# A cross-attention and expert kernel: a load's wait moved to its reader, and first-iteration work placed in other slots

## The chip, the core and the metric

The kernel runs on one core of a Trainium2 chip. The core has a matrix engine (PE), a vector engine (DVE), a scalar engine (ACT), a general engine (POOL) and a queue engine (SP) that issues the loads. Each works through its own list of instructions in order and waits on semaphores for the others. The metric is the device time of one execution in microseconds (us); times are medians of several executions.

## What is computed

The input `x` has 16 batches of 256 tokens by 256 values. A causal cross-attention over `ctx` of the same shape is added to it, and then an expert layer that picks 64 of 4096 experts per token (8 heads, the best 8 of 8 x 8 sums of key similarities each).

```
x = x + attention(layernorm(x), ctx, ctx, wq, wk, wv)
z = rmsnorm(layernorm(x)) * norm_w
sim1, sim2 = (z @ ffn_wq.T per head) . keys      # 64 similarities on each side
fs, fi = top8(top8(sim1) + top8(sim2))           # per head
hidden = gelu(z . expert_down[fi]) * relu(fs)
x = x + sum(hidden * expert_up[fi])
```

## The kernel before

One iteration stands for one batch, and the stages of several batches overlap in it: "front" (attention and normalisation of batch `it`, then its similarities), "pick" (the choice of experts of batch `it - 1`), "dense" (the products with all 4096 experts for batch `it - 2`) and "tail". Each iteration has 16 slots, `k` = 0 to 15, and every engine has a body that lists its work slot by slot; that order is written out by hand. Within a slot PE runs dense work, then pick work, then `front(it, k)`, then the set-up work of the first two iterations, `keys(k)` and `split_up(k)`.

The weights are prepared inside the first two iterations. `wq` and `wk` are multiplied into one matrix ahead of iteration 0 (L955 to L961, copied by ACT at L434); then PE waits for its copy and for `wv` (L964, L965). The front of iteration 0 turns the context and the normed input (slot 0, L1126), multiplies by the combined weight (slot 1, L1145), forms the scores (slot 2, L1152 and L1154), multiplies the context by `wv` (slot 3, L1160), turns the probabilities (slot 4, L1166) and applies them (slot 5, L1172). DVE takes the maxima of the scores at slot 2 (L873, L875) and forms the output rows and their moments from slot 6 on (L890). In slots 3 and 5 of iteration 0 PE also turns the layer's keys (L977) and multiplies them with `ffn_wq` (L986); ACT copies the result (`keys_raw`, L537) and DVE takes its largest value (L604, in `keys()`), from which a scale follows. ACT rounds the scaled keys to 16 bits (L551), and DVE makes the rest (L615).

The first expert matrix, `expert_down`, arrives in four chunks. POOL multiplies each by `norm_w` (L413), DVE takes each chunk's largest value (`down_largest`, L621), and `down_scales` makes the scaled identity `ident_down`. PE turns the matrix with it (`turn_down`, L999), ACT copies the high part (`high_down`, L574), PE subtracts it (`less_down`, L1007), and ACT copies the rest (`low_down`, L580): eight pairs of tiles, in the slots that `DOWN_AT` names. The second matrix, `expert_up`, goes the same way in iteration 1: `up_largest` (L642) and `up_scales` in iteration 0, then `split_up`: PE scales a pair (L1018), ACT copies the high part (L560), PE subtracts it one slot later (L1022), ACT copies the rest (L564). Sixteen pairs, two in each of the slots 2 to 9. The similarities are products of slots 10 to 13 (L1188).

The pick stage of iteration 1 runs on DVE: sums and maxima in slots 0 to 2, then, behind the maxima of the scores, `find_keys` (slot 3) and `encode` (slot 4); PE turns its result in slot 5 (L1085), ahead of L1172; one-hot tiles follow on DVE (L810 to L819) and products `S` on PE (L1099). The dense stage begins with iteration 2.

SP issues the loads in one order: `wq`, `wk`, x of batch 0, ctx of batch 0, `norm_w`, four chunks of `expert_down`, `wv`, x of batch 1, the keys, `ffn_wq`, four chunks of `expert_up`.

Of the kernel before, what the change touches and what calls it, by code (L numbers as in the profile page):

```python
# [6 lines left out]
def cross_attention_and_expert_ffn(  # L7
# [30 lines left out]
    ACT = mybir.ActivationFunctionType  # L38
# [11 lines left out]
    NPAIR = NE // 2  # L50
# [6 lines left out]
    S_AT = (8, 9, 10, 11, 12, 13, 14, 15)  # L57
    NCHUNK = 4
    UP_LAG = 3
    UP_FROM = 2  # L60
    TURNED = 6
    DOWN_AT = {8: (0, 2), 11: (2, 4), 13: (4, 8)}
    HOT_AT = (6, 8, 9, 10, 11, 12, 13, 14)
    HBUF = 3
    LOW_LAG = 2
# [16 lines left out]
    with es:  # L82
# [10 lines left out]
        keys_q = sb("keys_q", [P, 2, ND, NSIM], F16)  # L93
# [76 lines left out]
        keys_raw = sims[:]  # L170
        setup_room = w_lo[:, 1, :, :].rearrange("p e t -> p (e t)").bitcast(F32)
        norm_col = setup_room[:, 0:2]
        key_max, key_scale, key_exp = (setup_room[:, 2 + i : 3 + i] for i in range(3))
# [148 lines left out]

        def pairs_at(k):

            return [u for u in (2 * (k - UP_FROM), 2 * (k - UP_FROM) + 1) if 0 <= u < NPAIR]

        def pair_bank(u):
            return bank[u % 4][:].rearrange("p (e d) -> p e d", d=D)
# [100 lines left out]
        def _(act):  # L429
# [22 lines left out]
            def body(it, stages):  # L452
                for k in range(SLOTS):
# [46 lines left out]
                    if "front" in stages:  # L500
                        b = it
# [37 lines left out]
                        if 10 <= k < 14:  # L539
# [3 lines left out]
                            after(act, sims_used, (b - 1) * NT + i // 2 + 1 if not isinstance(b, int) or b > 0 else 0)  # L543
                            copy(sims[:, i // 2, (i % 2) * BANK : (i % 2 + 1) * BANK], f_ps[i % 2][:])
                    if it == 0 and k in DOWN_AT:
                        for q in range(*DOWN_AT[k]):
                            high_down(2 * q)
                            high_down(2 * q + 1)
                            if q == 0:
                                act.wait_ge(key_scale_ready, 1)  # L550
                                nc.scalar.activation(keys_q[:, 0], keys_raw, ACT.Copy,  # L551
                                                     scale=key_scale).then_inc(keys_hi_ready, 1)
                            low_down(2 * q)
                            low_down(2 * q + 1)
                    if lagged(stages, k, 1) and k < S_AT[0]:
# [30 lines left out]
        def _(dve):  # L586
# [13 lines left out]

            def keys():

                dve.wait_ge(keys_raw_ready, 2 * ND)
                nc.vector.tensor_reduce(key_max, flat(keys_raw), X, ALU.max,  # L604
                                        apply_absolute_value=True).then_inc(key_max_ready, 1)
                down_scales()
                dve.wait_ge(key_max_shared, 1)
                st.link(ts(key_scale, key_scale, 1e-30, None, ALU.max))
                power_of_two(key_exp, key_scale, st)
                inverse(key_scale, key_exp, st)  # L610
                st.link(ts(key_scale, key_scale, FULL, None, ALU.mult))
                dve.sem_inc(key_scale_ready, 1)
                up_largest(0)
                dve.wait_ge(keys_hi_ready, 1)
                nc.vector.scalar_tensor_tensor(keys_q[:, 1], keys_raw, key_scale, keys_q[:, 0], ALU.mult,  # L615
                                               ALU.subtract).then_inc(keys_q_ready, 1)

            def down_largest(i):

                dve.wait_ge(down_normed, i + 1)  # L620
                st.add(nc.vector.tensor_reduce(down_parts[:, i : i + 1], flat(down_in[:, chunk(i)]), X, ALU.max,  # L621
                                               apply_absolute_value=True))
                if i == NCHUNK - 1:
                    st.met()
                    st.link(nc.vector.tensor_reduce(down_max, down_parts, X, ALU.max))
                    dve.sem_inc(down_max_ready, 1)
# [12 lines left out]
            def up_largest(i):  # L639

                dve.wait_ge(up_loaded[i], 16)
                st.add(nc.vector.tensor_reduce(up_parts[:, i : i + 1], flat(up_in[:, chunk(i)]), X, ALU.max,  # L642
                                               apply_absolute_value=True))
                if i == NCHUNK - 1:
                    st.met()
                    st.link(nc.vector.tensor_reduce(up_max, up_parts, X, ALU.max))
                    dve.sem_inc(up_max_ready, 1)
# [195 lines left out]
            def body(it, stages):  # L843
# [4 lines left out]
                for k in range(SLOTS):  # L848
# [69 lines left out]
                    if "front" in stages:  # L918
                        if it == 0 and k == 9:
                            up_largest(1)  # L920
                            up_largest(2)
                            up_largest(3)
                        if k in (12, 13):
                            search(0, k == 13, b)
                        if k in (14, 15):
                            search(1, k == 15, b)
                    if it == 0 and k in (1, 3):
                        down_largest(k - 1)
                        down_largest(k)
                    if it == 0 and k == 13:  # L930
                        up_scales()
                for name, steps, count, stage in (("pick", pick, C_PICK, "pick"),
                                                  ("hot", hot, C_HOT, "pick"), ("final", fin, C_FINAL, "tail")):
# [13 lines left out]
        def _(pe):  # L947
# [14 lines left out]
                           start=(c == 0), stop=(c == ND - 1))  # L962
            t.then_inc(wqk_made, 1)
            pe.wait_ge(wqk_ready, 1)  # L964
            pe.wait_ge(wv_loaded, 16)  # L965

            def keys(k):

# [161 lines left out]
            def front(b, k):  # L1130
                def from_(name):
                    pe.wait_ge(copied, copy_no(b, name))

                if k == 0:
                    pe.wait_ge(ctx_loaded, 16 * (b + 1))
                    after(pe, copied, copy_no(b - 1, "sim2") if not isinstance(b, int) or b > 0 else 0)
                    turn_tiles(f_ps[0], ctx_in)
                    pe.wait_ge(normed_ready, NT * (b + 1))
                    after(pe, copied, copy_no(b - 1, "sim3") if not isinstance(b, int) or b > 0 else 0)
                    turn_tiles(f_ps[1], normed)  # L1140
                if k == 1:
                    from_("normed_t")
                    for c in range(ND):
                        for a in range(ND):
                            m = mm(f_ps[1][:, c * NTOK : (c + 1) * NTOK], wqk[:, a, c * P : (c + 1) * P],  # L1145
                                   normed_t[:, a, :], start=(a == 0), stop=(a == ND - 1))
                    fill(m)
                if k == 2:
                    from_("q_t")
                    for t in range(NT):  # L1150
                        for a in range(ND):
                            mm(f_ps[0][:, t * P : (2 * t + 1) * P], q_t[:, a, t * P : (t + 1) * P],  # L1152
                               ctx_t[:, a, 0 : (t + 1) * P], start=(a == 0), stop=(a == ND - 1))
                        m = mm(f_ps[0][:, 2 * t * P : (2 * t + 1) * P], ident_bf[:], causal[:], start=False, stop=True,  # L1154
                               skip_group_check=True)
                    fill(m)
                if k == 3:
                    for t in range(NT):
                        for a in range(ND):
                            m = mm(f_ps[1][:, t * D : (t + 1) * D], ctx_t[:, a, t * P : (t + 1) * P], wv[:, a, :],  # L1160
                                   start=(a == 0), stop=(a == ND - 1))
                    fill(m)
                if k == 4:
                    pe.wait_ge(probs_ready, 2 * (b + 1))
                    for i in range(3):
                        m = turn(f_ps[0][:, i * P : (i + 1) * P], probs[:, i * P : (i + 1) * P], ident[:])  # L1166
                    fill(m)
                if k == 5:
                    from_("probs_t")
                    for t, blocks in ((0, (0,)), (1, (1, 2))):  # L1170
                        for i, c in enumerate(blocks):
                            m = mm(f_ps[1][:, t * D : (t + 1) * D], probs_t[:, c * P : (c + 1) * P], v[:, i, :],  # L1172
                                   start=(i == 0), stop=(i == len(blocks) - 1))
                    fill(m)
                if 10 <= k < 14:

                    i = k - 10
                    t, c = i // 2, i % 2
                    if i == 0:
                        if isinstance(b, int) and b == 0:  # L1180
                            pe.wait_ge(keys_q_ready, 1)
                        from_("z_hi")
                        pe.wait_ge(z_lo_ready, b + 1)
                    else:
                        from_(f"sim{i - 2}") if i >= 2 else None
                    terms = [(zp, kp, a) for a in range(ND) for zp, kp in ((0, 0), (0, 1), (1, 0))]
                    for j, (zp, kp, a) in enumerate(terms):
                        m = mm(f_ps[c][:, :], z16[:, b % 3, zp, a, t * P : (t + 1) * P],  # L1188
                               keys_q[:, kp, a, c * BANK : (c + 1) * BANK], start=(j == 0), stop=(j == len(terms) - 1))
                    fill(m)  # L1190
# [24 lines left out]
```

## Time and profile before

| what | us |
|---|---|
| median of 3 executions | 1160.08 |
| lowest and highest | 1158.53, 1161.35 |
| the profiled execution, its own time | 1161.45 |
| its span, first to last instruction | 1159.6 |
| PE busy | 1110.6 |
| DVE busy | 1036.9 |
| ACT busy | 735.6 |

The profile is of one execution. "Busy" is the time in which an engine worked on an instruction; PEclk is the share of TensorE's full clock that was granted. The chain of waits follows the work that ended last back from the end, at each step to what released it. In a timeline a row merges instructions of one line, and the brackets give the idle time ahead of the row and what ended it. Numbers behind L are lines of the code.

### The profile page before, as it was taken

The page shows a single profiled execution, that of the slowest core. Times are in us where ns is not written, and L with a number is a line of the kernel's source. Part 1 is how long each engine was busy: PE and PEld are TensorE (multiplying, and loading weights), DVE is VectorE, ACT ScalarE, POOL GpSimd, SP SyncE. Part 2 cuts the span into 40 slices and gives each one's busy share as a digit, 9 for nine tenths or more (in the row PEclk, how much of TensorE's full clock was granted, in tenths as well). Part 3 has the DMA queues.
Part 4 walks back from the last instruction along what each step waited for, and adds up shares of the span by engine and source line. Part 5 has one row for each costly group of instructions (what it writes and reads, how often), then busy time and mean ns, then how long its engine had stood idle before and what let it go on. Part 6 is the DMA issues. An engine that isn't in the chain of part 4 may idle for free.

```text
span 1159.6 us, 38461 instructions
## 1 busy us (share of the span) xinstructions
PE 1110.6 (96%) x15946; PEld 909.5 (78%) x15946; DVE 1036.9 (89%) x3977; ACT 735.6 (63%) x1273; POOL 22.2 (2%) x25
## 2 busy tenths in 40 slices
PE   4789799999999999999999999999999999998998
PEld 3655578878888887878888887878888887876887
DVE  2697999999999999999999999999999999999833
ACT  1367666676666666576666666666666666664654
POOL 6000000000000000000000000000000000000000
PEclk7899899999999999999999999999999999999999
DMA  9300000100000000000000010000000000000000
GB/s 328 130 1 20 11 11 3 28 3 27 4 20 12 3 29 3 29 3 20 12 20 12 2 29 3 28 3 21 11 18 14 3 20 3 10 3 10 3 11 10
DMA packets 18462, 26.96 MB, mean 23 GB/s; under 512 B 1008, under 2 KB 17264, under 8 KB 17264
## 3 DMA queue, kind: packets, MB, share of 16 engines
q1 hardware_dynamic: 18288, 24.51, 6.5%
q8 instruction: 125, 2.05, 0.8%
q14 instruction: 49, 0.40, 0.1%
HBM read 20.32 MB, written 4.19 MB: 21 GB/s over the span
## 4 chain that ended last, share of the span: by engine, by line
PE 85%; DVE 10%; ACT 3%; issue 2%; DMA 0%; SPq 0%; DVEq 0%; ACTq 0%
PE bank L1065 27%; PE bank L1046 18%; PE bank L1048 9%; PE bank L1099 8%; PE bank L1188 7%; PE bank L1145 2%; PE bank L1160 2%; PE bank L1071 2%; PE bank L1172 2%; PE bank L1152 2%; PE bank L1126 2%; DVE top_at L716 2%; DVE hot_a L810 1%; PE bank L999 1%; DVE bank L831 1%
## 5 line engine op out<-in xcount | busy, mean ns | idle before, releaser
L1065 PE MATMUL bank<-z,down_t 128*128 128x256 f16 x3072 | 379.8, 274 | 1.5 <-DVE w_lo L839 0.9
L1046 PE MATMUL bank<-up,w_hi 128*128 128x256 f16 x2048 | 350.1, 273 | 6.1 <-DVEq L861 5.3
L1065 PEld LDWEIGHTS bank<-z,down_t 128*128 128x128 f16 x3072 | 296.0, 98 | 53.4 <-ACT w_lo L449 4.2
L458 ACT ACTIVATE bank<-bank,gelu_scale 128x512 f32<-128x512 f32 x256 | 169.5, 662 | 197.2 <-PE bank L1065 189.6
L1048 PE MATMUL bank<-up,w_lo 128*128 128x256 f16 x1024 | 279.7, 273 | 0.0
L1046 PEld LDWEIGHTS bank<-up,w_hi 128*128 128x128 f16 x2048 | 199.1, 98 | 48.2 <-issue 11.5
L495 ACT ACTIVATE s_all<-bank,s_scale 128x512 f32<-128x512 f32 x256 | 161.8, 684 | 86.1 <-PE bank L1099 86.1
L831 DVE TENSOR_TENSOR bank<-bank,s_all 128x512 f32<-128x512 f32 x256 | 177.3, 692 | 13.0 <-ACT bank L458 6.7
L442 ACT ACTIVATE w_hi<-bank 128x512 f16<-128x512 f32 x256 | 153.2, 598 | 49.4 <-DVE bank L831 49.3
L810 DVE TENSOR_TENSOR hot_a<-codes_t,col 128x2048 f16<-128x2048 f16 x128 | 155.2, 1212 | 2.1 <-PE bank L1099 1.6
L1099 PEld LDWEIGHTS bank<-hot_b,hot_a 64*128 64x128 f16 x8192 | 111.0, 93 | 33.2 <-issue 28.2
L1099 PE MATMUL bank<-hot_b,hot_a 64*128 64x32 f16 x8192 | 123.7, 173 | 4.9 <-DVE hot_b L819 4.2
L839 DVE TENSOR_TENSOR w_lo<-bank,w_hi 128x512 f16<-128x512 f32 x128 | 87.2, 681 | 36.1 <-ACT w_hi L442 36.0
L1048 PEld LDWEIGHTS bank<-up,w_lo 128*128 128x128 f16 x1024 | 100.3, 98 | 11.8
L716 DVE FIND_INDEX8 top_at<-top,sims 128x8 uint16<-128x64 f32 x512 | 100.2, 218 | 0.0
L1188 PE MATMUL bank<-keys_q,z 128*128 128x512 f16 x384 | 93.6, 381 | 0.7 <-DVE z L913 0.7
L819 DVE TENSOR_TENSOR hot_b<-hot_j,weights_t 128x1024 f16<-128x1024 f16 x128 | 88.6, 692 | 4.4
L449 ACT ACTIVATE w_lo<-bank 128x512 f16<-128x512 f32 x128 | 75.4, 589 | 0.5 <-PE bank L1071 0.5
L718 DVE MAX8 top<-sims 128x8 f32<-128x64 f32 x512 | 67.8, 210 | 0.2 <-DVE out_scale L590 0.2
L1188 PEld LDWEIGHTS bank<-keys_q,z 128*128 128x128 f16 x384 | 32.6, 98 | 33.7 <-DVE keys_q L615 1.0
L814 DVE TENSOR_TENSOR hot_j<-codes_t,col 128x512 f16<-128x512 f16 x128 | 53.4, 417 | 0.0
L742 DVE FIND_INDEX8 hot_j<-best,hot_a 128x8 uint16<-128x64 f32 x256 | 50.1, 218 | 0.0
(134 smaller groups left out, 1083.9 us busy)
## 6 DMA issues: line engine op xcount, KB each, us to landing
x_in<-in_x SPq DMA_DIRECT2D x16, 256.0 KB, 2.8
q_t<-in_ctx SPq DMA_DIRECT2D x16, 256.0 KB, 3.0
s_all<-in_L_ffn_expert_down SPq DMA_DIRECT2D x4, 1024.0 KB, 11.6
s_all<-in_L_ffn_expert_up SPq DMA_DIRECT2D x4, 1024.0 KB, 13.4
out_dram<-x SPq DMA_DIRECT2D x16, 256.0 KB, 2.2
up<-in_L_ffn_w_q SPq DMA_DIRECT2D x1, 2048.0 KB, 12.7
up<-in_L_ffn_keys SPq DMA_DIRECT2D x2, 256.0 KB, 13.4
up<-in_L_xattn_w_q SPq DMA_DIRECT2D x1, 256.0 KB, 2.7
```

Source lines behind the costliest of these rows:

```text
L442: nc.scalar.activation(w_hi[:, n % WBUF].rearrange("p e t -> p (e t)"), h_ps[n % HBUF][:], ACT.Copy).then_inc(w_hi_ready, 1)
L458: nc.scalar.activation(tile, tile, ACT.Gelu, scale=gelu_scale[:, 0:1]).then_inc(gelu_ready, 1)
L495: s = nc.scalar.activation(tiles[:, t, :, g * GT : (g + 1) * GT], s_ps[t][:].rearrange("p (n j) -> p j n", n=GT), ACT.Copy, scale=s_scale[ ...
L716: steps.add(nc.vector.max_index(top_at[:, s, t, h, :], top[:, s, t, h, :], sims[:, t, c : c + NKEY]))
L810: hot.add(nc.vector.tensor_tensor(hot_a[:, g % 2].rearrange("p t (c e) -> p t c e", e=2), every(0, P), pairs(col[:]).unsqueeze(1).to_broad ...
L819: nc.vector.tensor_tensor(hot_b[:, g % 2], hot_j[:].unsqueeze(2).to_broadcast(runs), weights_t[:, cols].unsqueeze(3).to_broadcast([P, GT, ...
L831: nc.vector.tensor_tensor(tile, tile, s_all[:, of % 2, 2 * j : 2 * j + 2, :].rearrange("p e t -> p (e t)"), ALU.mult).then_inc(w_ready, 1)
L1046: mm(acc[t], w_hi[:, (n - UP_LAG) % WBUF, e, cols], up[:, 2 * j + e, part, :], start=(j == 0 and e == 0 and t == 0 and part == 0), stop=Fa ...
L1048: u = mm(acc[t], w_lo[:, (n - UP_LAG) % WBUF, e, cols], up[:, 2 * j + e, 0, :], start=False, stop=last, skip_group_check=True)
L1065: h = mm(h_ps[n % HBUF][:, e * NTOK : (e + 1) * NTOK], down_t[:, gp, a, j * P : (j + 1) * P], z16[:, (it + 1) % 3, zp, a, :], start=(e == ...
L1099: m = mm(s_ps[t][:, i * NE : (i + 1) * NE], hot_a[rows, g % 2, i, :], hot_b[rows, g % 2, i, part, :], start=(part == 0), stop=(part == 1))
L1188: m = mm(f_ps[c][:, :], z16[:, b % 3, zp, a, t * P : (t + 1) * P], keys_q[:, kp, a, c * BANK : (c + 1) * BANK], start=(j == 0), stop=(j == ...
```

## The change

PE's wait for `wv` (L965) goes from ahead of all iterations to the product that reads `wv` (L1160, batch 0 only). In slot 8 of iteration 0 ACT rounds the keys ahead of the tiles of the first expert matrix rather than between them, and one pair of that matrix instead of two stands in slot 8, three instead of two in slot 11. The fourth maximum of the first matrix goes from DVE's slot 3 to the head of `keys()` in slot 7; the fourth maximum of the second goes from slot 9 to slot 12 and its scales from slot 13 to slot 14. The second matrix is split in slots 0, 1 and 5 to 10 of iteration 1 rather than 2 to 9; the subtraction of a pair still comes one slot after its copy.

```diff
     S_AT = (8, 9, 10, 11, 12, 13, 14, 15)
     NCHUNK = 4
     UP_LAG = 3
-    UP_FROM = 2
+    UP_AT = {0: (0, 2), 1: (2, 4), 5: (4, 6), 6: (6, 8), 7: (8, 10), 8: (10, 12), 9: (12, 14), 10: (14, 16)}
     TURNED = 6
-    DOWN_AT = {8: (0, 2), 11: (2, 4), 13: (4, 8)}
+    DOWN_AT = {8: (0, 1), 11: (1, 4), 13: (4, 8)}
     HOT_AT = (6, 8, 9, 10, 11, 12, 13, 14)
     HBUF = 3
     LOW_LAG = 2
...
 
         def pairs_at(k):
 
-            return [u for u in (2 * (k - UP_FROM), 2 * (k - UP_FROM) + 1) if 0 <= u < NPAIR]
+            return range(*UP_AT.get(k, (0, 0)))
 
         def pair_bank(u):
             return bank[u % 4][:].rearrange("p (e d) -> p e d", d=D)
...
                             after(act, sims_used, (b - 1) * NT + i // 2 + 1 if not isinstance(b, int) or b > 0 else 0)
                             copy(sims[:, i // 2, (i % 2) * BANK : (i % 2 + 1) * BANK], f_ps[i % 2][:])
                     if it == 0 and k in DOWN_AT:
+                        if k == 8:
+                            act.wait_ge(key_scale_ready, 1)
+                            nc.scalar.activation(keys_q[:, 0], keys_raw, ACT.Copy,
+                                                 scale=key_scale).then_inc(keys_hi_ready, 1)
                         for q in range(*DOWN_AT[k]):
                             high_down(2 * q)
                             high_down(2 * q + 1)
-                            if q == 0:
-                                act.wait_ge(key_scale_ready, 1)
-                                nc.scalar.activation(keys_q[:, 0], keys_raw, ACT.Copy,
-                                                     scale=key_scale).then_inc(keys_hi_ready, 1)
                             low_down(2 * q)
                             low_down(2 * q + 1)
                     if lagged(stages, k, 1) and k < S_AT[0]:
...
 
             def keys():
 
+                down_largest(3)
                 dve.wait_ge(keys_raw_ready, 2 * ND)
                 nc.vector.tensor_reduce(key_max, flat(keys_raw), X, ALU.max,
                                         apply_absolute_value=True).then_inc(key_max_ready, 1)
...
                         if it == 0 and k == 9:
                             up_largest(1)
                             up_largest(2)
-                            up_largest(3)
                         if k in (12, 13):
                             search(0, k == 13, b)
                         if k in (14, 15):
                             search(1, k == 15, b)
-                    if it == 0 and k in (1, 3):
-                        down_largest(k - 1)
-                        down_largest(k)
-                    if it == 0 and k == 13:
+                    if it == 0 and k == 1:
+                        down_largest(0)
+                        down_largest(1)
+                    if it == 0 and k == 3:
+                        down_largest(2)
+                    if it == 0 and k == 12:
+                        up_largest(3)
+                    if it == 0 and k == 14:
                         up_scales()
                 for name, steps, count, stage in (("pick", pick, C_PICK, "pick"),
                                                   ("hot", hot, C_HOT, "pick"), ("final", fin, C_FINAL, "tail")):
...
                            start=(c == 0), stop=(c == ND - 1))
             t.then_inc(wqk_made, 1)
             pe.wait_ge(wqk_ready, 1)
-            pe.wait_ge(wv_loaded, 16)
 
             def keys(k):
 
...
                                skip_group_check=True)
                     fill(m)
                 if k == 3:
+                    if b == 0:
+                        pe.wait_ge(wv_loaded, 16)
                     for t in range(NT):
                         for a in range(ND):
                             m = mm(f_ps[1][:, t * D : (t + 1) * D], ctx_t[:, a, t * P : (t + 1) * P], wv[:, a, :],
```

## Rows read from the trace of the kernel before

**Rows 1.** Windows: us; busy PE, PEld, DVE, ACT, POOL; PEclk; DMA share, GB/s.

```profile
15.10:32.10 17.00, 10.57 (x31) 7.98 (x31) 6.14 (x5) 2.70 (x7) 14.70 (x4) 0.50 1.07 376
...
49.20:56.00 6.80, 5.45 (x22) 4.67 (x23) 3.82 (x13) 2.49 (x3) 0.35 (x1) 0.50 0.00 0
124.30:127.60 3.30, 1.48 (x66) 0.95 (x64) 3.30 (x31) 1.87 (x4) 0.00 (x0) 1.00 0.00 0
127.70:134.50 6.80, 4.07 (x79) 3.36 (x80) 6.47 (x42) 2.99 (x5) 0.00 (x0) 0.50 0.01 2
215.00:280.00 65.00, 64.94 (x978) 53.75 (x976) 62.44 (x245) 43.12 (x75) 0.00 (x0) 1.00 0.05 13
```

**Rows 2.** Chain of waits, 0 to 60 us: start, duration, what ended last.

```profile
11.70 8.45 issue
...
37.42 7.11 PE bank L986 x64
...
50.29 3.79 PE bank L999 x16
...
54.70 1.90 ACT keys_q L551
```

**Rows 3.** Timeline of the SP queue, 0 to 60 us: start, duration, load issued.

```profile
6.30 0.66 SPq L339 DMA_DIRECT2D wv<-in_L_xattn_w_v  x1
...
15.92 1.38 SPq L339 DMA_DIRECT2D up<-in_L_ffn_w_q  x1
```

**Rows 4.** DMA issues: queue, count, KB each, us from issue to landing.

```profile
up<-in_L_ffn_w_q SPq DMA_DIRECT2D x1, 2048.0 KB, 12.7
...
wv<-in_L_xattn_w_v SPq DMA_DIRECT2D x1, 256.0 KB, 13.8
```

**Rows 5.** Timeline of DVE, first iteration: start, duration; in brackets idle before and releaser.

```profile
20.90 2.29 DVE L621 TENSOR_REDUCE w_lo<-s_all 128x1 f32<-128x2048 f32 x1 [2.17 <-POOL s_all L413]
...
30.74 0.41 DVE L875 TENSOR_REDUCE neg_max<-bank 128x1 f32<-128x256 f32 x1
...
47.00 2.29 DVE L604 TENSOR_REDUCE w_lo<-sims 128x1 f32<-128x2048 f32 x1 [3.01 <-ACT sims L537]
...
51.12 2.29 DVE L642 TENSOR_REDUCE w_lo<-s_all 128x1 f32<-128x2048 f32 x1
56.62 2.35 DVE L615 SCALAR_TENSOR_TENSOR keys_q<-sims,w_lo,keys_q 128x2048 f16<-128x2048 f32 x1 [3.21 <-ACT keys_q L551]
```

**Rows 6.** Timeline of ACT, first iteration.

```profile
33.18 0.60 ACT L436 ACTIVATE ctx_t<-bank 128x512 f32<-128x512 f32 x1 [1.08 <-PE bank L1160]
34.27 0.17 ACT L524 ACTIVATE w_lo<-bank 128x2 f32<-128x2 f32 x1 [0.49 <-PE bank L977]
```

**Rows 7.** Timeline of PE, first iteration.

```profile
35.85 1.56 PE L1172 MATMUL bank<-ctx_t,normed 128*128 128x256 f32 x6 [1.30 <-ACT normed L436]
...
59.72 2.75 PE L1188 MATMUL bank<-keys_q,z 128*128 128x512 f16 x12 [0.74 <-DVE z L913]
...
76.35 1.95 PE L999 MATMUL bank<-w_hi,s_all 128*128 128x128 f32 x16
...
79.22 1.95 PE L999 MATMUL bank<-w_hi,s_all 128*128 128x128 f32 x16
```

**Rows 8.** Timeline of PE, second iteration.

```profile
84.45 1.99 PE L1145 MATMUL bank<-normed_t,wqk 128*128 128x256 f32 x8 [1.33 <-ACT normed_t L436]
87.13 0.71 PE L1152 MATMUL bank<-ctx_t,q_t 128*128 128x128 f32 x4 [0.69 <-ACT q_t L436]
...
88.71 1.94 PE L1018 MATMUL bank<-s_all,w_hi 128*128 128x512 f32 x4
...
93.92 0.59 PE L1022 MATMUL bank<-up,minus 128*128 128x512 f16 x2
```

**Rows 9.** Timeline of DVE, second iteration.

```profile
88.99 0.29 DVE L873 TENSOR_REDUCE neg_max<-bank 128x1 f32<-128x128 f32 x1 [0.37 <-PE bank L1154]
...
99.38 0.88 DVE L890 SCALAR_TENSOR_TENSOR x<-bank,inv_sum,x_in 128x256 f32<-128x256 f32 x2 [4.94 <-PE bank L1172]
```

## What I expect of the change

> **What bounds the kernel now.** I read the stages first. In a stretch of the steady loop, 215 to 280 us, PE is busy 64.94 of 65 us and DVE 62.44 [rows 1]. Nothing of the change lies there, so it can only move the moment at which this stretch begins: a microsecond won before it is a microsecond of the total, if the engine that ends last there is the one that won it. So I read the start in order of time, in the chain of waits. After the combined weight is copied, PE stands still 8.45 us and only then turns the context and the normed input [rows 2]. The chain calls this "issue", that is, it names no releaser. The code names one: L965 waits for `wv`. That load is issued at 6.30 us [rows 3] and lands 13.8 us later [rows 4], at 20.1; PE starts at 20.15. The inputs of the turning were ready long before, and its first reader of `wv` is L1160, four steps on. Next I read who is late once PE is earlier: the DVE, ACT and PE timelines of the first iteration [rows 5 to 7], then those of the second, where the matrix split sits [rows 8, 9].
>
> **The wait for wv, moved to L1160.** PE turns from 11.7 instead of 20.15. At the granted clock of 1.00 the turning, L1145 and the scores would take about half of their present times; even at the 0.50 they had [rows 1] the scores, which end at 30.5 now (maxima 30.74 plus 0.41 begin behind them [rows 5]), would end near 30.5 - 8.45 = 22.0. From there the bound is another. DVE's maxima of the scores (L873, L875) are queued behind `down_largest(0)` and `(1)`, and the second of these waits for POOL until 20.90 and takes 2.29 [rows 5]: 23.19. The two maxima add about 0.65 (0.29 and 0.41, overlapping a little [rows 5, 9]): 23.85 instead of 31.15, so 7.3 of the 8.45 come through here. Ahead of the product with the values (L1172) lie ACT's exponentials, copies and the turned keys: 31.15 to 35.85 now, 4.70, of which 1.08 and 0.49 are waits of ACT for PE [rows 6, 7]; PE is earlier by then (`wv` at 20.1, L1160 behind it), so 3.13 remain and L1172 can start at 27.0. At 1.56 [rows 7], or less, it ends at 28.4 to 28.6. L986 needs `ffn_wq`, issued at 15.92 [rows 3], landing 12.7 later [rows 4]: 28.6. The queue is not touched, so this is a floor. L986 starts at 37.42 now [rows 2]; the most that this part can bring is 37.42 - 28.6 = **8.8 us**.
>
> **What the clock takes back.** Before L986 the changed PE has holes: from the scores' end to `wv`, then for the keys, then from about 23 to 27 with little but L1166. The trace shows a granted clock of 0.50 after holes: 49.2 to 56.0 after 5.3 us of rest (L986 and its turning end at about 45, L999 starts at 50.29 [rows 2]), and 127.7 to 134.5 after a stretch in which PE was busy 1.48 of 3.30 us [rows 1]. So I take it that the clock falls to 1.2 GHz around 25, and rises only in the long run of L986, at 32.1 as now [rows 1] (there the run is L1160 and what follows). From 27.0 to 32.1 PE then does half the work: 5.1 / 2 = 2.55 lost, less 0.2 that the floor at 28.6 hides: L986 ends about 2.35 later than at full clock. Front: 8.8 - 2.35 = **6.45**. The bounds are 8.8 (no fall) and 5.9 (a rise one microsecond later).
> The Trainium skill ("TensorE: Matmul & The Clock Gate", Part 4: PE-mode transpose) says that turning with an identity does not keep the clock up as products do. By it L977 and L1166, the only work in that hole, would not hold the clock, and the sum stays at 6.45; without it 8.8 would be nearer. No row here has turning alone for long enough to tell.
>
> **The maxima moved in the first iteration.** `down_largest(3)` leaves slot 3, where with the change it would have waited for POOL's last chunk and kept DVE from the first output rows; it now runs in `keys()`, ahead of L604. One chunk takes 2.29 [rows 5], with its small reduction about 2.5. DVE idles 3.01 there until ACT has written the raw keys [rows 5], and that idle time stays, since DVE and ACT both follow L1172 and L986. Cost nothing; without this cover 2.5.
>
> **Keys rounded first, one pair instead of two in slot 8.** ACT now waits for the key scale and rounds the keys (1.90 [rows 2]) before it copies the first turned tile. The times from here to the totals are on the old clock. The scale is ready just before `up_largest(0)` starts at 51.12 [rows 5], so the rounding runs from 51.05 to 52.95 instead of 54.70 to 56.60. The second turned tile is there only at 54.08 (50.29 + 3.79 [rows 2]), so the first one's later copy is hidden: zero. DVE has finished `up_largest(0)` at 53.4 (51.12 + 2.29), its L615 (2.35 [rows 5]) follows at once, to 55.8, the low part of z to 56.4. Similarities could start at 56.45 instead of 59.72 [rows 7]. PE reaches them at 55.2 with one pair done. The second pair, which cost 55.2 to 59.0 with the wait, goes to slot 11 at the 2.87 of a full-speed pair [rows 7]. So PE ends the first matrix 59.72 - 56.45 - 2.87 = **0.4** earlier.
> DVE gets further: `up_largest(1)` and `(2)` end at 56.4 + 2 x 2.24 = 60.9 and the search follows; the last maximum stands in slot 12, where DVE would otherwise wait for the second row tile's similarities, and `up_scales` in slot 14. By such adding the scales are through at about 75, and POOL makes `ident_up` from them in half a microsecond; PE asks for it at 82.7 (84.45 - 1.33 [rows 8], less 0.4): 7 us of margin, cost nothing. DVE enters the second iteration some 1.8 earlier.
> The clock again: with less work in slot 8, the rise after L999 may come later than now, and the 2.75 of the similarities [rows 7] may run at 0.50: between 0 and 2.75 lost. I take 0.7, near the lower end, because 3.79 us of L999 still run unbroken ahead of them.
>
> **The second matrix split over other slots.** In the second iteration DVE idles 4.94 us until L1172 [rows 9]: four slots of splitting stand between the scores and it on PE (1.94 for four L1018, the last of them overlapped [rows 8], plus the second halves and ACT's copies). Slots 2, 3 and 4 become empty, and slots 0 and 1 get two pairs each. Slot 0: 1.77 of L1018, of which PE's idle 1.33 before L1145 and the 0.4 above cover nearly all: +0.05. Slot 1: 1.77, and 0.43 of the 0.59 of two L1022, covered by the 0.69 before the scores [rows 8]: +1.5. The scores end near 90.45 instead of 88.9. DVE's maxima there waited only 0.37 [rows 9]; now they wait some 3.5 (0.37, the 1.8 above and 1.5), and `find_keys` and `encode` are queued behind them (from 88.99 + 0.65 to 99.38 - 4.94 = 94.44 [rows 9]: 4.8, 4.6 without the reciprocal), and PE's L1085, then L1172, behind `encode`. So: 90.5 + 0.7 + 4.6 = 95.8; 1.7 for L1085 and L1172 (1.56 at most [rows 7]): DVE starts L890 at 97.5 instead of 99.38 [rows 9], **1.8** earlier. Behind it the splitting of slots 5 to 10 runs beside the one-hot stage; z is turned earlier too, and DVE waits some tenths for one product of S that now has a splitting ahead of it. From there DVE is busy nearly without a break until the loop is PE's: **1.7** arrive. This includes the 0.4 of the part above.
>
> **Sum.** 6.45 + 1.7 - 0.7 = 7.45 against the profiled execution's 1161.45: 1154.0. Its time is 1.4 above the median of 1160.08; taken from the median: **1152.6**.
>
> **Rivals.**
> A (forecast, 1152.6): as summed. Its own range: front 5.9 to 7.4, later part -0.5 to 1.7, so 5.4 to 9.1 gained, 1151.0 to 1154.7.
> B: the clock does not fall ahead of L986, or has risen again when it starts. 8.8 + 1.7 = 10.5: 1149.6. For it: the front of the changed kernel has more work between 11.7 and 22 in one piece than that of before. Against it: the holes named above.
> C: the splitting in slots 0 and 1 costs more than it frees. The place is the scores of the second iteration with `encode` queued behind them; each microsecond past 90.45 is lost one for one, and from 1.8 on the later part is a loss. With L1145 not covering slot 0 at all and a second copy of ACT between the halves (about 3.3 more) the part is -1.6: 6.45 - 1.6 = 4.85, 1155.2. For it: PE runs its list in order. Against it: the idle time before L1145.
> D, slower: the clock stays at 1.2 GHz through the whole first iteration. A microsecond of full-speed PE work costs one more there, so from 10.5 us of such work on the kernel is slower than before. L986 (7.11 at 1.00) and the similarities alone make 9.9, two pairs of the first matrix would pass it: 1161 to 1165. Against it: the clock rose within such work in the kernel before.
> E, it does not do what it says: PE is held by something else at 11.7 (its record names no releaser). Then only the later 1 to 1.7 stay: 1159. Against it: the landing of `wv` fits the start to 0.05 us.
>
> **Chances.** A 0.55, B 0.27, C 0.12, D 0.03, E 0.03. The range reaches over A, B and C, with the 1 us by which runs differ about the median: 1148.5 to 1156.4. A measurement of this kernel can tell about 0.2%, 2.3 us, from no change: A, B and C lie beyond it, E within, D on both sides. Faster 0.94, within 0.2% 0.04, slower 0.02.
>
> **What would show it.** Turning (L1126) starting at about 11.7; L1160 waiting until 20.1; DVE's score maxima at 23.2 right behind L621; L986 starting between 28.6 and 30, with PEclk at 0.50 (A) or 1.00 (B) in 25 to 32; L604 without a longer wait than ACT; L551 ahead of the first L574; L1172 of the second iteration about 2 us closer to the end of the first matrix, with DVE idle before L873 (some 3 us) in place of before L890. The prediction is wrong if L986 starts after 31, if DVE's idle time in the second iteration is as long as before, or if the loop's PE share falls under 64.9 of 65.

## The result and the profile after

The changed kernel takes 1153.85 us (median of 5, 1152.43 to 1160.08) beside 1159.45 for the kernel before (5 executions in the same set): ratio 0.9955, interval 0.9939 to 0.9971, so 5.2 us less, where 7.45 were forecast. The forecast time of 1152.6 is 1.3 below the measured one, inside the range. A second set of five gave 0.9937, or 7.3 us less (below). The total came out; two of the terms behind it did not.

The profile on record is that of the longest of the five, 1160.08 us (span 1158.3), one of few executions of that kind. So a second profile of the same kernel follows, with 1153.85 us (span 1152.0); its run is the first of the experiments. I call the first the long execution and the second the usual one.

Windows of the long execution: us; busy PE, PEld, DVE, ACT, POOL; PEclk; DMA share, GB/s (they answer to [rows 1]).

```profile
11.30:24.80 13.50, 8.86 (x48) 6.51 (x47) 5.38 (x5) 4.18 (x12) 13.50 (x4) 1.00 1.07 373
24.90:52.10 27.20, 21.41 (x91) 19.88 (x91) 16.88 (x43) 6.47 (x10) 4.78 (x3) 0.50 0.50 194
...
93.20:96.50 3.30, 3.30 (x11) 2.69 (x10) 0.08 (x1) 1.08 (x2) 0.00 (x0) 0.50 0.00 0
...
215.00:280.00 65.00, 64.90 (x978) 53.93 (x977) 62.43 (x245) 43.14 (x75) 0.00 (x0) 1.00 0.05 14
```

Its PE timeline, first iteration (lines have moved: L1165 was L1160, L1177 L1172, L989 L986, L1002 L999, L1193 L1188; rows 2 and 7 answer; in the runs below the numbers shift again by a few lines, and the operands tell which product a row is):

```profile
12.16 0.66 PE L1129 MATMUL bank<-ident,q_t 128*128 128x128 f32 x4 [0.69 <-ACT wqk L434]
...
19.22 1.99 PE L1165 MATMUL bank<-wv,ctx_t 128*128 128x256 f32 x8 [0.80 <-DMA wv<-in_L_xattn_w_v]
...
25.76 2.93 PE L1177 MATMUL bank<-ctx_t,normed 128*128 128x256 f32 x6 [1.35 <-ACT normed L436]
28.49 13.75 PE L989 MATMUL bank<-up 128*128 128x64 f32 x64
```

L986 in PE's timeline of the kernel before:

```profile
37.25 7.25 PE L986 MATMUL bank<-up 128*128 128x64 f32 x64
```

The long execution's DVE timeline ([rows 5, 9]):

```profile
20.05 2.29 DVE L622 TENSOR_REDUCE w_lo<-s_all 128x1 f32<-128x2048 f32 x1 [2.17 <-POOL s_all L413]
22.25 0.28 DVE L874 TENSOR_REDUCE neg_max<-bank 128x1 f32<-128x128 f32 x1
...
44.73 2.29 DVE L605 TENSOR_REDUCE w_lo<-sims 128x1 f32<-128x2048 f32 x1 [7.08 <-ACT sims L537]
...
87.72 0.29 DVE L874 TENSOR_REDUCE neg_max<-bank 128x1 f32<-128x128 f32 x1 [3.28 <-PE bank L1157]
```

The wait is gone: PE turns at 12.2 and waits for `wv` at L1165. The maxima follow L622 at 22.25, bound by POOL as worked out, and L989 starts at 28.49, 8.8 us earlier than L986 did. Then it takes 13.75 us in place of 7.25, because the clock fell at 24.9 and stayed at 1.2 GHz through all of L989 and beyond, to 52. L605 starts only 2.27 us earlier than at 47.00 [rows 5]; 6.5 of the 8.8 were given back there.

### The profile page after: what moved, and what is told of

Its sections match the earlier page's. It is cut to its first block, busy times and chain, and to the rows that moved or that the text cites. A ratio compares the mean times of both kernels' runs of the same rounds, so it can differ in the third digit from the quotient of the medians.

```text
span 1158.3 us, 38461 instructions
## 1 busy us (share of the span) xinstructions
PE 1116.5 (96%) x15946; PEld 915.5 (79%) x15946; DVE 1036.9 (90%) x3977; ACT 736.2 (64%) x1273; POOL 22.2 (2%) x25
## 3 DMA queue, kind: packets, MB, share of 16 engines
HBM read 20.32 MB, written 4.19 MB: 21 GB/s over the span
## 4 chain that ended last, share of the span: by engine, by line
PE 84%; DVE 10%; ACT 2%; issue 2%; POOL 1%; DMA 1%; SPq 0%; DVEq 0%; ACTq 0%; POOLq 0%
PE bank L1068 27%; PE bank L1049 18%; PE bank L1051 9%; PE bank L1102 9%; PE bank L1193 7%; PE bank L1074 2%; PE bank L1177 2%; PE bank L1148 2%; PE bank L1165 2%; PE bank L1129 2%; DVE top_at L717 2%; PE bank L1155 2%; DVE hot_a L811 1%; PE bank L1021 1%; PE bank L989 1%
## 5 line engine op out<-in xcount | busy, mean ns | idle before, releaser
L1193 PE MATMUL bank<-keys_q,z 128*128 128x512 f16 x384 | 93.6, 381 | 1.3 <-DVE z L914 1.3
L1193 PEld LDWEIGHTS bank<-keys_q,z 128*128 128x128 f16 x384 | 32.6, 98 | 34.2 <-DVE keys_q L616 1.5
```

## The experiments

Theory 1: the moved wait makes the gain, and the clock takes some back at L986. Theory 2: the front gives 8.7 us, and the rest of the change takes some back. Both are partly right, so theories 3 and 4 follow below. "Before" is the kernel before, timed with each set.

**The usual execution of the changed kernel** (no edit).

> The changed kernel itself, for a profile of its usual execution (the one on record was the slowest of five) and as the reference on the same chip. If the clock decides, an execution near the median has L986 at 7.1 us in place of 13.6 and starts the dense loop some 5 us earlier than the slow one; its low-clock stretches lie at the similarities of the first iteration or at L1177 of the second instead. Median 1153 to 1155 us.

1153.56 us (1152.66 to 1154.64) beside 1160.67 before: ratio 0.9937, interval 0.9924 to 0.9949. Windows, columns as above:

```profile
25.60:28.80 3.20, 2.98 (x8) 2.45 (x9) 1.33 (x2) 0.16 (x1) 3.20 (x1) 0.50 1.07 409
29.00:39.00 10.00, 7.40 (x67) 7.16 (x66) 8.32 (x28) 2.91 (x5) 0.39 (x2) 1.00 0.91 362
39.20:45.90 6.70, 4.16 (x17) 3.51 (x17) 6.31 (x14) 2.83 (x3) 0.35 (x1) 0.50 0.00 1
87.00:90.20 3.20, 3.20 (x11) 2.60 (x9) 0.07 (x1) 1.09 (x2) 0.00 (x0) 0.50 0.00 0
```

The issue of `ffn_wq` in SP's timeline; it lands 12.7 later, at 27.8:

```profile
15.10 1.38 SPq L339 DMA_DIRECT2D up<-in_L_ffn_w_q  x1
```

PE timeline, both iterations:

```profile
25.82 2.93 PE L1177 MATMUL bank<-ctx_t,normed 128*128 128x256 f32 x6 [1.35 <-ACT normed L436]
28.54 7.42 PE L989 MATMUL bank<-up 128*128 128x64 f32 x64
...
47.87 2.75 PE L1193 MATMUL bank<-keys_q,z 128*128 128x512 f16 x12 [1.27 <-DVE z L914]
...
86.81 0.53 PE L1088 MATMUL bank<-ident,hot_a 128*128 128x128 f16 x4 [2.72 <-DVEq L801]
87.14 2.87 PE L1177 MATMUL bank<-ctx_t,normed 128*128 128x256 f32 x6
```

DVE timeline:

```profile
38.45 2.29 DVE L605 TENSOR_REDUCE w_lo<-sims 128x1 f32<-128x2048 f32 x1 [0.76 <-ACT sims L537]
...
81.46 0.29 DVE L874 TENSOR_REDUCE neg_max<-bank 128x1 f32<-128x128 f32 x1 [3.27 <-PE bank L1157]
...
90.13 0.88 DVE L891 SCALAR_TENSOR_TENSOR x<-bank,inv_sum,x_in 128x256 f32<-128x256 f32 x2 [3.21 <-PE bank L1177]
109.57 1.23 DVE L811 TENSOR_TENSOR hot_a<-codes_t,col 128x2048 f16<-128x2048 f16 x1 [0.92 <-PE bank L1102]
111.77 2.12 DVE L719 MAX8 top<-sims 128x8 f32<-128x64 f32 x16
```

The clock falls here too (25.5), L1177 runs slowly (2.93), but it has risen by 29 and L989 takes 7.42. The slow L1177 costs little: L989 follows it at 28.54, some 0.7 behind the landing of `ffn_wq`. L605 starts 47.00 - 38.45 = 8.55 us earlier. The two executions differ by 0.6 us in when the clock fell, and by 6.3 at L605. In the second iteration the clock falls a second time, at 87, after PE waited 2.72 for `encode`, and L1177 takes 2.87. The maximum in `keys()` is hidden: DVE still idles 0.76 ahead of L605.

**The wait alone.** In the kernel before:

```diff
             pe.wait_ge(wqk_ready, 1)
-            pe.wait_ge(wv_loaded, 16)
...
                 if k == 3:
+                    if b == 0:
+                        pe.wait_ge(wv_loaded, 16)
```

> The kernel before with the wait for wv moved alone. Theory 1 (the clock takes the front's gain back): L986 starts at 28.7 as in the changed kernel, and its time decides: 7.1 us at a granted clock of 1.00, 13.6 at 0.50. L604 then starts about 8.5 or about 2.3 us earlier than 47.0, and the median lies between 1151 and 1157 us. Theory 2 (the rest of the change takes it back): the moved wait alone gives 8.7 us every time, about 1150.5, less than the whole change's 1153.85.

1154.18 us (10 executions, 1153.03 to 1160.67) beside 1160.63: ratio 0.9956, interval 0.9943 to 0.9970. DVE timeline:

```profile
30.21 2.29 DVE L621 TENSOR_REDUCE w_lo<-s_all 128x1 f32<-128x2048 f32 x1 [2.18 <-POOL s_all L413]
...
33.03 0.87 DVE L890 SCALAR_TENSOR_TENSOR x<-bank,inv_sum,x_in 128x256 f32<-128x256 f32 x2
...
39.41 2.28 DVE L604 TENSOR_REDUCE w_lo<-sims 128x1 f32<-128x2048 f32 x1
```

Nearly all of the gain is there without the other edits. The median lies where theory 1 has it (1151 to 1157), not at the 1150.5 of theory 2. L604 starts 47.00 - 39.41 = 7.59 us earlier [rows 5], 0.96 less than in the usual execution of the whole change. Part of that is the fourth maximum, which stays in slot 3: DVE comes to its first output rows at 33.03.

**All but the wait.** The changed kernel with the edit above taken back.

> The changed kernel with the wait for wv put back ahead of the first iteration. Theory 1: the later edits are worth 0 to 2 us alone, 1157.5 to 1159.5 us; L986 starts at 37.4 at the high clock and takes 7.1. Theory 2: the later edits cost what the front gains, so this is slower than the kernel before, 1161 us or more.

1161.53 us (10 executions, 1160.07 to 1164.16) beside 1160.63: ratio 1.0018, interval 1.0007 to 1.0029. Theory 1's 1157.5 to 1159.5 is out; the loss of theory 2 is there, but a small one. PE timeline of the longest of the ten:

```profile
56.73 4.19 PE L1192 MATMUL bank<-keys_q,z 128*128 128x512 f16 x12 [1.05 <-DVE z L914]
...
97.40 2.87 PE L1176 MATMUL bank<-ctx_t,normed 128*128 128x256 f32 x6
```

The similarities take 4.19 in place of 2.75 [rows 7], and L1176 of the second iteration 2.87; the clock was at 0.50 at both. So theory 3: the later edits win what was forecast in the order of the work and lose it to the clock, at these two places. Theory 4: the later edits do give the 1.7 of the prediction, and only the front is worth less; theory 4b: the late scores of the second iteration take it, whatever the clock does.

**Products that nothing reads, in PE's holes.** Two runs, the first without the last line, the second with all. Both filled too much: a product of 512 columns takes 0.89 us (4.46 / 5 in the row below), not the 0.44 of the expectation.

```diff
+            def spin(dst, n):
+                for _ in range(n):
+                    mm(dst[:], ident[:], flat(wqk[:]), start=True, stop=True)
...
                 if k == 4:
+                    if b == 0:
+                        spin(bank[0], 2)
                     pe.wait_ge(probs_ready, 2 * (b + 1))
...
+                    if b == 0:
+                        spin(bank[0], 3)
+                    if b == 1:
+                        spin(bank[5], 5)
```

> The changed kernel with five products of the identity and the combined weight (512 columns, 0.44 us each at full clock) that nothing reads, in PE's waits ahead of L986: two ahead of the turned probabilities, three behind them. Theory 1: PE has no hole between 22 and 26 us, the granted clock stays 1.00 up to the end of L986, which takes 7.1 us in place of 13.6; the median falls to about 1151 us and its executions lie closer together than the changed kernel's 1152.4 to 1160.1. Theory 2: the time stays at 1153.85 or rises by what the five products add.

> As the run before, with five more such products in the second iteration where PE waits for the encoded picks (90.3 to 93.1 us in the changed kernel's profile). Theory 1: the clock does not fall there either, L1177 of that iteration takes 1.35 us in place of 2.67, and the median is up to 1.3 us below that of the run before, about 1150 us. Theory 2: no difference from the run before.

1157.0 us (ratio 0.9971, 12 executions, 1153.41 to 1158.36) and 1155.03 us (0.9967, 12 executions, 1153.73 to 1158.54). PE timeline of the second:

```profile
85.70 4.46 PE L1136 MATMUL bank<-wqk,ident 128*128 128x512 f32 x10
```

These fall on their size: 4.46 us of filling in a hole of 2.7 hold L1088 up. The product behind it takes 1.51, so the clock was kept there, but the times decide nothing between the theories.

**Wait and maximum; then the split or the keys besides.** The wait alone, with `down_largest(3)` in `keys()`; the second run adds `UP_AT`, the third instead the keys rounded first and `DOWN_AT`, each as in the diff of the change.

> The moved wait and the first matrix's fourth maximum in keys(), nothing else. With the wait alone DVE waited for POOL's last chunk (2.18 us) and for that maximum ahead of its first output rows, and L604 started 0.6 us after ACT had written the raw keys. Theory 3 (the later edits give nothing or cost 1 us): this is 0.6 us below the wait alone, 1153.5 us, and not above the whole change. Theory 4 (the later edits give the 1.7 us of the prediction, only the front is worth less): about 1.7 us above the whole change.

> As the run before, with the second matrix split in slots 0, 1 and 5 to 10. Theory 3: PE waits 2.7 us for encode, the clock falls there in most executions, L1172 of the second iteration takes up to 2.7 us, and the products S wait for splittings: 0 to 1.5 us above the run before. Theory 4: 1.3 us below it.

> As the run two before (wait and maximum), with the keys rounded first and one pair in slot 8, three in slot 11. Theory 3: PE works 1.3 us less in one piece ahead of the similarities, they run at the low clock in part of the executions (4.2 us or more in place of 2.75), and the median is 0 to 1 us above that run. Theory 4: 0.4 us below it.

1153.36 us (ratio 0.9935), 1154.13 (0.9951) and 1154.92 (0.9942), beside 0.9937 for the whole change in the same set. The intervals overlap (each about 0.0013 to either side, 0.0018 for the second). Two of five edits give the time of the whole change, which speaks for theory 3; a gain of 1.7 (0.0015) from the others is at the edge of what these medians can tell, so the traces have to decide (the table below). PE timeline of the split:

```profile
86.95 0.59 PE L1087 MATMUL bank<-ident,hot_a 128*128 128x128 f16 x4 [2.72 <-DVEq L801]
87.33 2.87 PE L1176 MATMUL bank<-ctx_t,normed 128*128 128x256 f32 x6
```

and of the keys:

```profile
48.01 4.14 PE L1192 MATMUL bank<-keys_q,z 128*128 128x512 f16 x12 [1.05 <-DVE z L914]
```

Each edit brings its own slow stretch along, without the other. The similarities are a toss: of the nine profiles in which the keys are rounded first, they take 2.75 us in five, both of the whole change among them, and 4.08 to 4.44 in four. In the five profiles with two pairs in slot 8 they take 2.75 each time.

In the run with the split the clock did not fall ahead of L988 at all, although the same turning and the same waits stand there. Windows, columns as above, and PE timeline:

```profile
11.10:38.20 27.10, 18.15 (x122) 15.12 (x121) 15.41 (x34) 7.59 (x18) 18.31 (x5) 1.00 1.04 386
```

```profile
28.34 7.33 PE L988 MATMUL bank<-up 128*128 128x64 f32 x64 [0.45 <-issue]
```

**The second hole filled to size.** As the filling above, with products of 256 columns (`wqk[:, 0, :]`), only `spin(bank[5], 5)`.

> The changed kernel with five products of the identity and half the combined weight (256 columns, 0.44 us each at full clock, half of the earlier ones, which overran the hole) that nothing reads, only in the second iteration's hole ahead of L1088. Theory 3 (the clock takes the split's gain): the clock stays at 1.00 there, L1177 takes 1.35 us in place of 2.67, DVE starts L891 about 1.3 us nearer to the end of the first matrix (16.6 in place of 17.95 us), and the median falls by about 1.3 us, to 1152.3. Theory 4b (only the late scores cost): no change.

1152.56 us (1151.14 to 1153.16): ratio 0.9928, interval 0.9916 to 0.9941. PE and DVE:

```profile
88.11 0.38 PE L1088 MATMUL bank<-ident,hot_a 128*128 128x128 f16 x4 [0.56 <-DVEq L801]
88.33 1.51 PE L1184 MATMUL bank<-ctx_t,normed 128*128 128x256 f32 x6
...
89.97 0.88 DVE L891 SCALAR_TENSOR_TENSOR x<-bank,inv_sum,x_in 128x256 f32<-128x256 f32 x2 [1.75 <-PE bank L1184]
```

The scores are as late as before and `encode` too; only the clock is kept, and L1184 takes 1.51 in place of 2.87. DVE's wait falls from 3.21 to 1.75, 1.46 us. This decides for theory 3 at this place. The median is 1.0 below the changed kernel's, in another set; the ratios, 0.9928 and 0.9937, cannot tell the two apart.

**The first hole filled to size.** `spin(bank[0], 2)` and `spin(bank[0], 3)`, of 256 columns.

> The changed kernel with two such half products ahead of the turned probabilities of the first iteration and three behind them. Theory 1: the clock is 1.00 from 21 us to the end of L989, L1177 takes 1.35 us, L989 still starts at 28.6 (ffn_wq lands there) and takes 7.3; the median stays near 1153.5 us and no execution lies near 1160. If the hole is not what lowers the clock, L989 takes 13.6 us in some execution again.

1153.66 us (1153.06 to 1154.35; ratio 0.9945). None of the five lies near 1160, but the same holds for the unfilled kernel in the second set. PE timeline:

```profile
22.00 2.60 PE L1170 MATMUL bank<-wv,ctx_t 128*128 128x256 f32 x8
...
28.02 1.46 PE L1186 MATMUL bank<-ctx_t,normed 128*128 128x256 f32 x6
29.31 7.25 PE L989 MATMUL bank<-up 128*128 128x64 f32 x64
```

In this execution the front ran slowly first (L1170 at 22.0) and the clock was high by the hole, so the hole was not put to the test. With the same slow start and the hole left open (the run before) the product also took 1.56 and L989 7.25. Inconclusive.

**Splitting in the hole.** The changed kernel with the pairs one slot earlier, so that useful work fills it; then the same split on wait and maximum alone.

```diff
-    UP_AT = {0: (0, 2), 1: (2, 4), 5: (4, 6), 6: (6, 8), 7: (8, 10), 8: (10, 12), 9: (12, 14), 10: (14, 16)}
+    UP_AT = {0: (0, 2), 1: (2, 4), 4: (4, 6), 5: (6, 8), 6: (8, 10), 7: (10, 12), 8: (12, 14), 9: (14, 16)}
```

> The changed kernel with the second matrix split in slots 0, 1 and 4 to 9 in place of 0, 1 and 5 to 10, so that two pairs stand in PE's hole ahead of encode. Theory 3: the hole shrinks from 2.7 to about 1 us, the clock stays up, L1177 takes 1.35 us, the products S wait less: 1.3 to 2 us below the changed kernel, 1151.5 to 1152.3. Theory 4b: no change or slower.

> The moved wait, the fourth maximum in keys() and the split of the run before, without the keys rounded first and the other moved maxima. Theory 3: the similarities of the first iteration run at full clock every time (the two pairs of slot 8 stand ahead of them); against the run before this loses 0.4 us where its similarities are at full clock and wins 1.0 to 1.5 where they are not: 1151.5 to 1153 us, with a narrower spread.

1152.58 us (6 executions, 1148.78 to 1157.17; ratio 0.9925, interval 0.9910 to 0.9939) and 1151.88 us (1151.02 to 1157.96; ratio 0.9935, interval 0.9915 to 0.9954). The profile of the first is of the long kind. PE and DVE:

```profile
28.58 13.76 PE L989 MATMUL bank<-up 128*128 128x64 f32 x64
...
93.17 0.38 PE L1088 MATMUL bank<-ident,hot_a 128*128 128x128 f16 x4 [1.00 <-DVEq L801]
93.39 1.51 PE L1177 MATMUL bank<-ctx_t,normed 128*128 128x256 f32 x6
...
95.03 0.88 DVE L891 SCALAR_TENSOR_TENSOR x<-bank,inv_sum,x_in 128x256 f32<-128x256 f32 x2 [1.75 <-PE bank L1177]
116.17 2.12 DVE L719 MAX8 top<-sims 128x8 f32<-128x64 f32 x16
```

The hole is 1.00, L1177 takes 1.51, and still the execution needs 1157.17, for L989 took 13.76 again. Both versions have medians below that of the changed kernel, by 1.0 and 1.7 across sets; the intervals overlap, so I don't call them faster than it.

**The stretches behind the front, in the traces.** What the front does ends at the start of the key maximum (L604, later L605). From there to the search of the second iteration the traces of different executions can be laid side by side, whatever their fronts did. Times in us between starts: the key maximum, PE's first turning of the second iteration, DVE's output rows there (L890, later L891), the search (`top<-sims`). The runs with the first hole filled are left out.

| profile | to the turning | to the output rows | to the search | together |
|---|---|---|---|---|
| before | 35.08 | 17.30 | 21.14 | 73.52 |
| wait alone | 35.08 | 17.29 | 21.14 | 73.51 |
| wait and maximum | 35.07 | 17.30 | 21.15 | 73.52 |
| ... and the split | 35.08 | 17.09 | 22.81 | 74.98 |
| ... and the keys | 36.03 | 17.30 | 21.14 | 74.47 |
| whole change, usual execution | 34.64 | 17.04 | 21.64 | 73.32 |
| whole change, long execution | 34.63 | 17.06 | 21.65 | 73.34 |
| all but the wait | 36.09 | 17.01 | 21.66 | 74.76 |
| second hole filled to size | 35.98 | 15.57 | 21.65 | 73.20 |
| split in slot 4, whole change | 34.64 | 15.56 | 21.14 | 71.34 |
| split in slot 4, wait and maximum | 35.08 | 15.57 | 21.14 | 71.79 |

The keys first win 0.44 in the first column, or lose 0.9 where the similarities ran at half the clock. The split wins 1.73 in the second column where the clock is kept and 0.2 to 0.3 where it falls. In slots 5 to 10 it loses 0.5 or more in the third, where DVE then waits for a product S (0.92 in DVE's timeline of the usual execution); with slot 4 it does not. So the later edits come to 0.2 as they were made and to 2.2 with slot 4: theory 3, not 4 or 4b.

## Why the prediction held, and where its steps failed

**The wait for wv**: right. PE turns from 12, `wv` at L1165, maxima right behind L622, L989 8.8 us earlier in the long execution and 8.7 in the usual one. The floor under it was not where the prediction had it: `ffn_wq`, issued earlier than before, landed at 27.7 and 27.8 in these two, and L989 started at 28.5 behind the slow L1177. In the run with the split, PE does wait for the landing: 0.45 ahead of L988 at 28.34, with `ffn_wq` issued at 15.55 and landing 12.7 later. Rival E is out: the wait alone brought the median from 1160.63 to 1154.18.

**What the clock takes back**: the fall near 25 came in both profiles of the changed kernel (24.9 and 25.5), but it is not the rule: of the nine traces with the wait moved and this hole open it stands in three (25.0 in the split with slot 4), and in six the clock was high from the hole to the end of L986. The step after the fall failed: that the clock "rises only in the long run of L986, at 32.1" is not what happens. In the usual execution the clock is up by 29, so only L1177 is slow, 1.3 us, of which some 0.7 reach L989: front 8.55, not 6.45; this is rival B ("or has risen again when it starts"). In the long execution 13.7 us of L986 in one piece did not bring it up: front 2.27, a part of rival D. The forecast lay between two kinds of execution, at a value that neither has.

**The maxima in keys()**: right, hidden by 0.76 us in the usual execution. Left in slot 3 it costs at most 0.8, not 2.5: L604 starts at 39.41 with the wait alone and L605 at 38.60 with the maximum moved too. The times (1154.18 and 1153.36, in two sets) cannot tell that apart.

**Keys first, one pair in slot 8**: the 0.4 came where the similarities ran at full clock (0.44 in the table). The charge of 0.7 for the clock is in truth 0 or 1.4 (2.75 or 4.08 to 4.44), the latter in four of nine profiles: near the 0.7 as a mean, but no execution pays it.

**The second matrix split**: this step failed. The order of the work was read rightly: DVE's new wait was forecast at some 3.5 and is 3.27, and the scores come 1.46 later against the first turning (81.46 - 73.09 beside 88.99 - 82.08), forecast 1.5, so rival C is out. With the clock kept, the split and the keys would give 0.44 + 1.73 - 0.5, the 1.7 that was forecast. But the hole was taken as DVE's wait alone. PE waits 2.72 in the same place, and I did not charge the clock for that, although I did so for the hole in the front. It costs 1.46 (the filled hole), so 1.7 became 0.2. One of the prediction's own signs of being wrong came with it: DVE's idle time ahead of the maxima and the output rows of the second iteration is 3.27 + 3.21 = 6.48, longer than the 0.37 + 4.94 = 5.31 of before [rows 9]. Part of this is only that DVE arrives earlier (with the split but without the other late edits the first wait is 1.82). The search starts, in DVE's timeline of the kernel before, at

```profile
120.52 2.12 DVE L718 MAX8 top<-sims 128x8 f32<-128x64 f32 x16
```

and in the usual execution of the changed kernel at 111.77, 8.75 earlier, of which 8.55 were won by L605.

**The sum.** 8.75 are won by then, but the spans differ by 1159.6 - 1152.0 = 7.6. The rest lies at the far end of the loop, which the change does not touch. Windows of the usual execution, columns as above:

```profile
1053.00:1059.60 6.60, 5.53 (x26) 3.69 (x27) 5.88 (x20) 0.81 (x2) 0.00 (x0) 0.50 0.14 42
```

The same place in the kernel before:

```profile
1063.00:1066.30 3.30, 3.30 (x18) 2.38 (x16) 3.16 (x9) 0.00 (x0) 0.00 (x0) 0.50 0.26 84
```

There the clock falls in both kernels, for 6.6 us in the one profile and 3.3 in the other. That goes with the time in all fourteen traces: from the search to the end of the span it is 1038.7 to 1039.2 us in the seven with the shorter fall (before, and six variants) and 1040.0 to 1040.4 in the seven with the longer one. Both lengths occur with and without the split, so the missing 8.75 - 7.6 = 1.15 go with the execution and not with an edit. What decides the length was not tried. Against the forecast sum of 7.45 the front gave 2.1 more, the split with the keys 1.5 less, the charge of 0.7 was not taken, and 1.15 went at the end. These nearly cancel (+0.15): that the total agrees better than its terms is luck.

The Trainium skill ("TensorE: Matmul & The Clock Gate", Part 4: PE-mode transpose) says that turning with an identity does not keep the clock up as products do. The falls at 24.9, 25.0 and 25.5, behind L980 and L1171, agree with it. But the hole there is also partly empty, the run that was to tell these apart did not meet the case, and with the split on wait and maximum the same turning stood in the same place at 1.00 throughout.

## What to carry to other kernels

A wait that is removed moves later waits to other places; list PE's new holes, and charge the clock at each of them, those that come from another engine's waiting too. Here a hole of 2.72 us took back 1.46 of the 1.73 that the step which made it had won; useful work that fills such a hole without holding up what follows, as the split in slot 4, keeps the clock. If executions of one kernel come in two kinds, profile both before a step is judged. And where medians cannot tell two versions apart, compare the same stretch in their traces, between two events that both have.

## What the runs showed that I had not expected

L986 at half the clock stays there: 64 float32 products of 64 columns with their weight loads in one piece of 13.75 us, from 28.49 to 42.24, and the granted clock is 0.50 until 52. The split with slot 4 shows it a second time (13.76 us, 0.50 from 25.0 to 52.3). The same 64 start in the usual execution just ahead of the clock's rise and run at 1.00 for nearly all of their 7.42. Why the clock did not rise in the long executions was not tried.

In seven of the twelve traces with the wait moved, PE runs the multiplication by the combined weight (L1145 before) in 3.78 us rather than 1.99, at half the clock. It cost little: in the five of them with the first hole open, the product with `ffn_wq` still starts at 28.7 to 29.0, at most some 0.5 behind that load's landing.

Few executions are of the long kind, judged by their time: one of 5 on record and none of 5 in the second set, one of 10 with the wait alone, one of 7 with the split besides, one of 6 in each of the last two runs. Two of them are profiled. What decides between the kinds is open: in the two long ones the clock fell at 24.9 and 25.0, in the usual one at 25.5.
